# An attention and expert block on eight cores: score work begins on the first token tile alone, and the last expert's steps are split up

### What is the reference?

```python
x = x + layernorm(attention(layernorm(x), W1, b1, W2, b2))     # 16 heads of width 16, causal
x = x + layernorm(ffn(layernorm(x)))

def attention(x, W1, b1, W2, b2):
    q, k, v = split(heads(x @ W1 + b1))
    w = softmax(mask(q @ k.T / 4))
    return (w @ v) @ W2 + b2

def ffn(x):                                   # 16 experts, all computed; 8 picked per token; one shared expert
    scores = sigmoid(x @ gate_w.T)
    combine = 2.826 * normalized(scores, where top8(scores + expert_bias))
    ye = (silu(x @ w_gate[e].T) * (x @ w_up[e].T)) @ w_down[e].T
    return sum_e(combine[e] * ye[e]) + shared_expert(x)
```

### Which lines change?

At the front, the first scores wait for the q and k of tile 0 alone (two products, six placements). The q and k products of tile 1, its six placements and the first two v products become steps between score units (`BEHIND`). Three constants are cast on ScalarE instead of VectorE, and the placing matrix is rounded earlier on ScalarE. The stacks of group 1 are loaded behind the maxima of half 0, the first expert's weights are loaded behind the sums of half 0, and the rounding of the projection weights moves from the half-1 and half-2 maxima to those of halves 3 and 4.

At the end, the weighted sum of half of the last-but-two and last-but-one rounds goes through ScalarE and GpSimd (`BESIDE`), the last round's gate and down products go by parts into banks of their own, and the last layernorm goes by 128-token blocks, one of them on VectorE directly.

```diff
-QK_FIRST = 2 * NT
-V_FIRST = NBLK // 2 // NT
+QK_FIRST = 2
+QK_STORED = 2 * NT
-PLACE_BANKS = (2, 3, 4, 5)
+PLACE_BANKS = (2, 3, 6, 7)
...
-    PRODUCTS_BEHIND = (2, 6, 15, 18, 22, 26)
-    others = dict(zip(PRODUCTS_BEHIND, [("qk", n) for n in range(QK_FIRST, len(QK_ORDER))]
-                      + [("v", n) for n in range(V_FIRST, NBLK // 2)]))
-    TO_MAXIMA, ROUND_TRIP = (3, 5, 3), (6, 14)
+    BEHIND = {1: [("qk", 2)], 4: [("qk", 3)], 11: [("v", 0)], 12: [("v", 1)], 17: [("qk", 4)], 21: [("qk", 5)],
+              25: [("qk", 6)], 29: [("qk", 7)], 33: [("v", 2)], 36: [("v", 3)]}
+    for i in range(PLACES):
+        BEHIND.setdefault(6 + 2 * (i // 2), []).append(("place", PLACES + i))
+    TO_MAXIMA, ROUND_TRIP = (1, 5, 3), (6, 14)
...
             @block.sync
-                load_stacks(1)
...
-                        rows_placed(sp, 0)
                         load_stacks(2)
...
+                    if step.kind == "negate" and step.args[0] == 0:
+                        rows_placed(sp, 0)
+                        load_stacks(1)
                     if step.kind == "negate" and step.args[0] == 1:
                         rows_placed(sp, 1)
                         load_stacks(3)
+                    if step.kind == "negate" and step.args[0] == 3:
+                        sp.wait_ge(s_sum, 16)
                         sp.wait_ge(s_set, 5)
                         load_expert(0)
...
             @block.gpsimd
-                fill(FILLS * (NG - 1) - filled)
+                fill(FILLS * (NG - 2) - filled)
...
+                    if step.kind == "negate" and step.args[0] == 0:
+                        fill(FILLS)
...
+                        if n in BESIDE:
+                            pool.wait_ge(s_acc, accumulated(LAST - 3))
+                            for s in range(FIRST_BESIDE, SUB):
+                                pool.wait_ge(s_scaled, by_others(n - 1) + s - FIRST_BESIDE + 1)
+                                pool.tensor_tensor(y[:, t, s], y[:, t, s], beside(n, s), ALU.add).then_inc(s_beside, 1)
...
             @block.vector
-                dve.wait_ge(s_mask, 32)
-                dve.wait_ge(s_id, 16)
-                for dst, src in ((mask, masks_stage), (identr, ident[:]), (spread, spread_stage)):
-                    dve.tensor_copy(dst[:], src).then_inc(s_set, 1)
-                split_qk(2, ps[:, 0])
-                split_qk(3, ps[:, 1])
-                place_odd(0)
-                place_odd(1)
+                for m in range(1, PLACES, 2):
+                    place_one(m, ps[:, PLACE_BANKS[m % len(PLACE_BANKS)]])
...
-                copy_v(0, ps[:, 6])
-                copy_v(1, po)
...
+                def gate_last(n):
+                    gate_chunk(n, 0)
+                    low_chunk(n, 0)
+                    gate_chunk(n, 1)
+                    accumulate_one(n - 1, 0)
+                    low_chunk(n, 1)
...
+                        s, direct = SUB - 1, es_[0][:, 1, 0]
+                        dve.wait_ge(n_y.power, n_y.pieces * (t + 1))
+                        dve.scalar_tensor_tensor(direct, y[:, t, s], n_y.rs[:, t, s:s + 1], x[:, t, s],
+                                                 ALU.mult, ALU.add).then_inc(s_direct, 1)
...
             @block.scalar
                 round_w1(1)
+                act.wait_ge(s_place, 16)
+                act.activation(place_flat, place_stage, ACT.Copy).then_inc(s_placer, 1)
                 normed(1)
                 act.wait_ge(s_b1, 16)
                 round_qk(0, ps[:, 2])
                 round_x(1)
                 round_qk(1, ps[:, 3])
-                act.wait_ge(s_place, 16)
-                act.activation(place_flat, place_stage, ACT.Copy).then_inc(s_placer, 1)
-                round_qk(2, ps[:, 0])
-                round_qk(3, ps[:, 1])
-                place_even(0)
-                place_even(1)
+                act.wait_ge(s_mask, 32)
+                act.wait_ge(s_id, 16)
+                for dst, src in ((mask, masks_stage), (identr, ident[:]), (spread, spread_stage)):
+                    act.activation(dst[:], src, ACT.Copy).then_inc(s_set, 1)
+                for m in range(0, PLACES, 2):
+                    place_one(m, ps[:, PLACE_BANKS[m % len(PLACE_BANKS)]])
...
             @block.tensor
                 qk_product(1, ps[:, 3])
-                v_product(0, ps[:, 6])
-                v_product(1, po)
+                pe.wait_ge(s_placer, 1)
+                for m in range(PLACES):
+                    if m >= len(PLACE_BANKS):
+                        placed_by(m - len(PLACE_BANKS))
+                    place_one(m, ps[:, PLACE_BANKS[m % len(PLACE_BANKS)]])
                 pe.wait_ge(s_xl, 2 * KC)
-                qk_product(2, ps[:, 0])
-                qk_product(3, ps[:, 1])
-                pe.wait_ge(s_placer, 1)
-                place_stacks(0)
-                place_stacks(1)
...
+                def down_last(n, r):
+                    pe.wait_ge(s_h, KC * (n + 1))
+                    pe.wait_ge(s_hl, KC * n + 1)
+                    products_of(0, 0)
+                    products_of(1, 0)
+                    pe.wait_ge(s_hl, KC * n + 2)
+                    products_of(0, 1).then_inc(s_yp, 1)
+                    products_of(1, 1).then_inc(s_yp, 1)
+                    for s in (2, 3):
+                        products_of(s, 0)
+                        products_of(s, 1).then_inc(s_yp, 1)
```

More of the change, by code:

```diff
@@ L170, in attention_schedule @@
     steps, due = [], []
-    users = {RING - 1: (0, "v", 0)}
+    users = {}
     count = {}
@@ L227, in attention_schedule @@
         unit("first", *f)
-        if done in others:
-            unit(*others[done])
+        for other in BEHIND.get(done, ()):
+            unit(*other)
         if done + 1 == first_count(n):
@@ L502, in build, with beside, accumulated, by_others @@
         s_ob = [sem(f"out_done{t}") for t in range(NT)]
+        s_scaled, s_beside, s_direct = sem("down_scaled"), sem("accumulated_beside"), sem("normed_with_x")
         def y_banks(n):
             return ORDER[n][1] if n < NT * WBUF else n % 2
+        LAST = len(ORDER) - 1
+        BESIDE = (LAST - 2, LAST - 1)
+        FIRST_BESIDE = SUB // 2
+        def beside(n, s):
+            return es_[n % STAGES][:, 0, s - FIRST_BESIDE]
+        def accumulated(n):
+            return SUB * (n + 1) - (SUB - FIRST_BESIDE) * sum(m <= n for m in BESIDE)
+        def by_others(n):
+            return (SUB - FIRST_BESIDE) * sum(m <= n for m in BESIDE)
+        def ps_down(n, s):
+            return ps[:, s, 0:D] if n == LAST else ps_y(n)[:, s]
+        def down_ready(n, s):
+            return SUB * n + (s + 1 if n == LAST else with_bank(s))
         def banks_before(n):
@@ L519, in build @@
         FILLS = 6
-        STORED = [16 * 2 * QK_FIRST, 16 * 2 * len(QK_ORDER)]
+        STORED = [16 * 2 * QK_STORED, 16 * 2 * len(QK_ORDER)]
         def places():
@@ L725, in split, with residual_one @@
                                            ).then_inc(s_el, 1)
+                def residual_one(s):
+                    pool.wait_ge(n_y.done, s + 1)
+                    pool.tensor_tensor(x[:, 0, s], x[:, 0, s], xn[:, s], ALU.add).then_inc(s_ob[0], 1)
                 for step in ATTENTION + EXPERTS:
@@ L747, in _ @@
                             split(w + WBUF)
+                        if n in BESIDE:
[3 more added lines that the diff above has]
+                                pool.tensor_tensor(y[:, t, s], y[:, t, s], beside(n, s), ALU.add).then_inc(s_beside, 1)
+                        if n == LAST - 1:
+                            residual_one(3)
                         if w == NW - 1:
@@ L750, in _ @@
                     if step.kind == "finish" and step.args[0] == 0:
-                        for s in range(SUB):
-                            pool.wait_ge(n_y.done, s + 1)
-                            pool.tensor_tensor(x[:, 0, s], x[:, 0, s], xn[:, s], ALU.add).then_inc(s_ob[0], 1)
+                        for s in range(3):
+                            residual_one(s)
             @block.vector
@@ L791, in copy_v, with place_one @@
                     last.then_inc(s_vc, 1)
[L793 to L804, removed]
+                def place_one(m, src):
+                    to = places()[m % PLACES]
+                    dst = placed(m // PLACES, *to)
+                    dve.wait_ge(s_pl, m + 1)
+                    if to[0]:
+                        one_rows = bc[:, 4 + to[1] % 2:5 + to[1] % 2]
+                        last = dve.tensor_scalar(dst, src, one_rows, None, ALU.add)
+                    else:
+                        last = dve.tensor_copy(dst, src)
+                    last.then_inc(s_pd, 1)
                 split_x(0)
@@ L860, in scale, with gate_chunk @@
                     dve.tensor_tensor(on[:, n % 2], on[:, n % 2], inverses, ALU.mult).then_inc(s_an, 1)
+                def gate_chunk(n, k):
+                    dve.wait_ge(s_th, KC * n + k + 1)
```

(183 more changed lines are left out.)

### Where does the old version spend its time?

The page is one execution under the profiler, slowest core; times in us unless marked ns, Lnnn a source line. Parts: engine busy times, 40 slices in busy tenths (PEclk is TensorE's granted clock), DMA queues, the critical chain, the costliest instruction groups (busy, mean ns, idle before and its releaser), DMA issues.

```text
span 520.9 us, 7796 instructions; the slowest of 8 cores (516.4 to 520.9 us)
## 1 busy us (share of the span) xinstructions
PE 489.3 (94%) x2922; PEld 385.7 (74%) x2922; DVE 359.4 (69%) x739; ACT 201.1 (39%) x366; POOL 190.1 (37%) x219
## 2 busy tenths in 40 slices
PE   7898997998999799999999999999999999999993
PEld 3776764766657454698788888888888888888882
DVE  3688983589966955368578757666666666575776
ACT  3641255654553579423232222322232323223233
POOL 7984020332330422204009845523553255410013
PEclk9898999999999999999999999999999999999997
DMA  7266662022000103000001321011201110000002
GB/s 204 99 148 197 171 123 79 4 65 64 2 4 1 44 22 100 25 1 0 2 1 62 107 76 61 1 62 62 60 2 60 62 62 0 2 0 1 1 0 81
DMA packets 15100, 27.57 MB, mean 53 GB/s; under 512 B 5868, under 2 KB 8568, under 8 KB 15064
## 3 DMA queue, kind: packets, MB, share of 16 engines
q1 hardware_dynamic: 13704, 26.87, 17.9%
q0 software_dynamic: 1152, 0.20, 0.5%
q10 hardware_dynamic: 208, 0.02, 0.0%
HBM read 21.53 MB, written 5.24 MB: 51 GB/s over the span
## 4 chain that ended last, share of the span: by engine, by line
PE 76%; DVE 13%; DMA 4%; ACT 3%; issue 2%; POOL 1%; SPq 1%; ACTq 0%; POOLq 0%; DVEq 0%
PE banks L295 60%; PE banks L1207 8%; DVE max L966 7%; PE banks L1310 5%; DMA w_stage<-in_w 2%; DMA sums<-attn_raw 2%; PE banks L1211 1%; ACT probs L1101 1%; PE banks L1180 1%; PE banks L1153 1%; DVE k_stack L848 0%; PE banks L1232 0%; DVE qk_lo L780 0%; POOL q_stack L559 0%; DVE attn_raw L860 0%
## 5 line engine op out<-in xcount | busy, mean ns | idle before, releaser
L295 PE MATMUL banks<-xT_hi,k_stack 128*128 128x512 f32 x544 | 176.6, 396 | 0.9 <-issue 0.8
L295 PEld LDWEIGHTS banks<-xT_hi,k_stack 128*128 128x128 f32 x544 | 102.3, 188 | 24.6 <-issue 1.6
L295 PE MATMUL banks<-xT_lo,k_stack 128*128 128x512 f32 x272 | 107.5, 395 | 0.0
L966 DVE TENSOR_REDUCE max<-banks 128x1 f32<-128x512 f32 (+3 forms) x160 | 92.5, 627 | 21.2 <-PE banks L1207 10.7
L1101 ACT ACTIVATE probs<-banks 128x512 f32<-128x512 f32 (+2 forms) x160 | 81.9, 560 | 62.4 <-PE banks L1211 40.4
L295 PEld LDWEIGHTS banks<-k_stack 128*128 128x128 f32 x816 | 101.9, 190 | 4.3 <-DVE k_stack L873 0.9
L295 PE MATMUL banks<-k_stack 128*128 128x256 f32 x816 | 103.2, 283 | 0.8 <-DVE k_stack L873 0.7
L1125 ACT ACTIVATE probs<-banks 128x512 f32<-128x512 f32 x68 | 40.8, 599 | 162.5 <-PE banks L295 162.4
L867 DVE SCALAR_TENSOR_TENSOR probs<-probs,banks 128x512 f32<-128x512 f32 x68 | 46.7, 687 | 79.6 <-ACT probs L1125 79.5
L720 POOL TENSOR_TENSOR k_stack<-w_stage,one 128x512 fp32r<-128x512 f32 x39 | 45.1, 1156 | 114.3 <-PE banks L295 114.3
L1207 PE MATMUL banks<-q_stack,k_stack 128*128 128x256 f32 (+2 forms) x224 | 63.1, 351 | 4.2 <-DVE max L966 4.1
(11 more groups left out here) (122 smaller groups left out, 439.5 us busy)
## 6 DMA issues: line engine op xcount, KB each, us to landing
w_stage<-in_w SPq DMA_DIRECT2D x17, 768.0 KB, 4.3
qk_scratch<-qk_hi SPq DMA_DIRECT2D x8, 256.0 KB, 2.4
qk_scratch<-qk_lo SPq DMA_DIRECT2D x8, 256.0 KB, 3.1
q_stack<-qk_scratch SPq DMA_DIRECT2D x12, 128.0 KB, 2.9
k_stack<-qk_scratch SPq DMA_DIRECT2D x6, 256.0 KB, 5.7
out<-x SPq DMA_DIRECT2D x4, 256.0 KB, 2.2
w_stage<-in_w SPq DMA_DIRECT2D x2, 384.0 KB, 9.7
w_stage<-in_place SPq DMA_DIRECT2D x1, 768.0 KB, 11.4
```

The source lines that it names most:

```text
L295: last = pe.matmul(out, a(c), b(c), start=(c == 0 and n == 0), stop=(c == chunks - 1 and n == 2))
L966: dve.tensor_reduce(m[:, par[0]:par[-1] + 1, pr, i % SUB], heads(step, par, 0, span[1] - span[0]), AX.X, ALU.max).then_inc(s_mx, 1)
```

### What were the times without the change?

| what | us |
|---|---|
| median of 3 runs (lowest, highest) | 524.54 (522.28, 524.65) |
| profiled execution, its own time | 522.71 |
| its span on the slowest core, which the rows show | 520.9 |
| TensorE busy in the span | 489.3 |
| VectorE busy in the span | 359.4 |
| VectorE busy between 50 and 60 us, and between 60 and 70 us | 10.00 and 9.41 |
| VectorE busy between 110 and 120 us, and between 120 and 140 us | 9.93 and 19.40 |
| TensorE busy between 270 and 505 us | 235.00 of 235 |

### What happened to the run time?

New time over old: 1.0064, so slower.

The changed kernel takes 526.31 us (median), the kernel before 523.24 us beside it. The ratio is 1.0064, 95% interval 1.0050 to 1.0078: about 3 us slower.

A forecast was written before the change was run, and what follows sets the result against it. VectorE was taken to bound the front and TensorE to be full from 270 us. Front 2 to 3 us, half 0's sums 1 to 2 and end 2 make 6 us: 524.5 to 518.5 us, between 513 and 523.5.

The forecast's parts named there:

- The first score: Front: first score starts near 28 us instead of 33.3, about 5 us earlier, after six placements and an earlier ScalarE rounding.
- The front: Front: casts leaving VectorE and some idle time among evictions, less the wait for the new first score, win 2 to 3 us.
- VectorE, said to be full from about 36 to 72 us: Front: the row maxima keep VectorE full from about 36 to 72 us, and TensorE waits for it.
- whatever the front saves should reach the end: From 270 us on: TensorE is full, so the front's saving, put at 2 to 3 us, should reach the end.
- The way to the other side: Group 1's stacks late for half 2, or VectorE stalls on tile 1's steps: 4 us lost, 526 us; slower 0.08.
- The sums of half 0: They take 7.91 us to land while stacks and expert weights load; loading the expert later gives about 1 to 2 us.
- The end: End: TensorE's 0.67 us wait before its last products and a shorter final stretch, by blocks, together give 2 us.
- The stretch from the end of the last products to the last sum: End: 5.5 us, from 512.8 to 518.3, shortens to about 4 by going by blocks.

### Why was the prediction wrong?

The main cause of the slower time: the stacks (the operands of the scores) of head group 2 reach the SBUF too late for half 3, the fourth of the eight halves, because group 1's loads were put behind the maxima of half 0, where the last stores of q and k to DRAM, from which group 2's stacks are read, then run behind them; the last one takes 7.82 us to land. (A half is one group of heads with one tile of queries; its row maxima are taken first, and used as rows of the stacks.) TensorE waits 5.74 us for these stacks, and runs at half clock (0.50 granted) from 73.3 to about 79 us behind the wait. With group 1's loads alone put back to an earlier place, the kernel fell from 522.10 to 519.17 us (median of the four cores whose clock stayed up), beside 519.45 us of the kernel before: the whole loss.

Point by point:

- The first score was forecast near 28 us and came at 25.63. The front was to win 2 to 3 us. At the maxima of half 1 the slowest cores of the two traces show a lead of 2.73 us (64.80 to 62.07), the medians of the eight cores 1.6: the step held on the slowest cores and fell a little short by the medians. VectorE, said to be full from about 36 to 72 us, was busy for 32.9 of these 36 us in the kernel before, and for 6.26 of the 8 us from 42 to 50 us.
- That whatever the front saves should reach the end is the step that failed. It held VectorE and TensorE to be the only limits between the front and the full TensorE, and had no term for the DMA chain beside them: last store, landing, twelve loads, landing. In the kernel before, that chain's loads began at 53.6 us; in the changed kernel at 62.0 us, with the scores that need them ready to start at 67.6 us and the stacks there at 73.2. A lead on the engines only makes such a wait longer. The lead of 2.73 us at half 1 became a lag of 2.20 us at half 2.
- The way to the other side was named with a time of 526 us, close to the 526.31 measured, as stacks of group 1 coming too late for half 2. These came in time, before half 2's first scores at 62.76 us; it was the next group, delayed through the stores between. So the near number is in part luck. A slower kernel was given a chance of 0.08, with no figure for when the loads of each group land and are needed.
- The sums of half 0 (the divisors of the softmax, which come by DMA) were to give 1 to 2 us, with the first expert loaded later. VectorE's wait for them did fall, from 6.08 to 0.73 us, but no gain is seen: from half 2's to half 3's maxima the slowest cores take 18.68 us against 19.29 before, and by the medians of the eight cores it is 18.5 against 18.2. With group 1's loads early, so without the long wait ahead of it, it is 18.0 to 18.5 on the four cores whose clock stayed up. That VectorE's wait stood off the path there is the likely reading, and no run tests it alone.
- The end was to give 2 us. With the new end alone the kernel before fell by 0.9 us, with ranges that overlap (516.2 to 519.1 beside 518.2 to 520.0); the two traces give 1.0. The stretch from the end of the last products to the last sum was to go from 5.5 to about 4 us, and went to 5.09 (515.31 to 520.40): this term was put too high. What came is the earlier start of the last products, 2.86 us behind those ahead of them instead of 3.69. From that start to the last sum it is 8.49 us against 8.62: cutting the last layernorm into blocks gave nearly nothing, since VectorE makes the four weighted sums and four statistics one after another, and these nearly fill its time from 513.55 to 518 us, as the chain shows:

```profile
513.55 0.50 DVE probs L938
...
514.92 0.44 DVE norm_y_stats L924
...
516.66 0.48 DVE probs L938
517.16 0.44 DVE norm_y_stats L924
...
518.23 0.81 POOL norm_y_rstd L340
...
519.07 0.53 DVE w_stage L1073
```

Why the front brings nothing even without the late stacks is shown in part. With group 1's loads early, the rows of half 0's maxima, which reach the stacks by DMA too, run among these loads, and TensorE waits 1.2 to 2.1 us there (for these rows on five of the eight cores read, four in each of two executions; for VectorE on the other three). From half 0's to half 1's maxima these cores take 24.4 to 25.1 us, and 26.6 to 26.7 on the two where TensorE runs at half clock behind the wait; the changed kernel takes 23.3 us, without such a wait. So 1.1 to 1.8 us go, about the lead of 1.6 us that the median core has, and about 3.3 us where the clock falls too. The later loads do keep the rows' way free, and pay more for it one group on. The kernel before has stops there as well: on its slowest core TensorE waits 2.2 us for VectorE and runs at half clock behind it, and on five of its eight cores it waits 0.3 to 2.8 us for such rows. With them the kernel before takes 21.2 us (median of its cores) for this stretch.

Whether the later rounding of the projection weights costs anything is open. With it and the first expert's load put back besides, the kernel took 5.8 us more, since ScalarE then waited 8.6 us for these weights. VectorE's part of the rounding takes 1.22 us in the new place as in the old one. What an order would give that keeps both ways free was not tried.

### What carries over to other kernels?

Before moving a transfer, write down for it and for all that is issued behind it in the same queue when it is issued, when it lands and when its reader wants it; here no core of the kernel before waited for a load of stacks, and the change made the next group's late. A lead won on the engines shortens the time only if the loads that the lead runs into come earlier too. And when a wait vanishes, ask which other transfer now shares the DMA engines at that moment.

### What did the runs show of the hardware?

A 256 KB store took 7.82 us to land with the loads of group 1 and three more pairs of stores issued in the 12 us ahead of it, and 2.87 us where these loads had gone out earlier. Among the sync engine's loads, rows of 4 KB took 4.79 us to land when ScalarE issued them and 4.3 us when GpSimd did; in the changed kernel, where these loads went out behind them, GpSimd's took 1.7 us. The Trainium skill, page "DMA: Bandwidth & Descriptors", section "Issuing engines are not separate DMA queues", says that DMAs started by different engines run on the same DMA engines and interleave; these rows agree with it.

A wait of 5.74 us was followed by nearly 6 us at the granted clock 0.50, the 1.2 GHz level; with group 1's loads early, a wait of 2.1 us on core 4 was followed by the granted clock 0.50 from 48 to 50 us, and a wait of 2.0 us on core 5 of the same execution by 1.00 throughout. The Trainium skill, page "TensorE: Matmul & The Clock Gate", section "HAM oscillation — how this bites in real kernels", tells of waits for DMA that are paid a second time as slow products behind them; the 0.50 behind the 5.74 us agrees.
